# Hidden FFN tile transposed by DMA, down projection one section later, part of the causal mask in spare contraction rows

**Profile.** How to read it: one execution, slowest core, us unless ns; L and a number is a source line. 1 busy time by engine, 2 the same in 40 slices (tenths; PEclk the granted TensorE clock), 3 DMA queues, 4 the chain that set the end, 5 groups by cost and what they waited for, 6 DMA issues and landing times. The chain is left out here.

```text
span 1724.8 us, 45975 instructions
## 1 busy us (share of the span) xinstructions
PE 1604.0 (93%) x15430; PEld 1305.7 (76%) x15430; DVE 1442.1 (84%) x3097; ACT 1352.3 (78%) x3145; POOL 1142.5 (66%) x1873
## 2 busy tenths in 40 slices
PE   3699999999999999999999999999999999999985
PEld 2577777777778778777777877877777787787763
DVE  5288888888888888888888888888888888888884
ACT  2388888888788888888878888888888888888873
POOL 3567667676776766767677677676666767766632
PEclk9899999999999999999999999999999999999997
DMA  3322232223223223222322322322332232232210
GB/s 119 108 96 84 93 102 97 87 95 111 82 85 111 84 90 106 89 95 94 108 88 84 111 84 87 108 85 95 99 102 89 88 111 84 84 111 84 86 41 13
DMA packets 116600, 158.31 MB, mean 92 GB/s; under 512 B 14608, under 2 KB 66960, under 8 KB 116368
## 3 DMA queue, kind: packets, MB, share of 16 engines
q1 hardware_dynamic: 115088, 155.24, 27.3%
q10 hardware_dynamic: 1280, 0.14, 0.1%
HBM read 37.88 MB, written 16.78 MB: 32 GB/s over the span
## 5 line engine op out<-in xcount | busy, mean ns | idle before, releaser
L818 DVE TENSOR_REDUCE row_max<-psum 128x8 f32<-128x1024 f32 x256 | 311.6, 1217 | 19.4 <-PE psum L477 19.0
L690 ACT ACTIVATE s_low<-psum,row_max 128x128 f32<-128x128 f32 x1024 | 279.1, 400 | 0.3 <-DVE row_max L818 0.3
L697 ACT ACTIVATE prob_t<-psum 128x1024 f32<-128x1024 f32 x256 | 271.6, 1061 | 2.1
L487 PE MATMUL psum<-ident,s_low 128*128 128x128 f32 x2048 | 265.3, 272 | 0.7 <-ACT s_low L682 0.7
L995 POOL TENSOR_TENSOR ln<-ln,minus_half 128x1 f32<-128x1 f32 x128 | 70.2, 549 | 256.4 <-DVE ln L867 256.4
L487 PEld LDWEIGHTS psum<-ident,s_low 128*128 128x128 f32 x2048 | 230.7, 141 | 2.4 <-issue 1.1
L477 PE MATMUL psum<-k_stk,q_stk 128*128 128x256 f32 x1024 | 210.9, 328 | 0.0
L705 ACT ACTIVATE th<-psum,sm 128x512 f32<-128x512 f32 x256 | 179.7, 702 | 18.7 <-PE psum L578 17.8
L578 PE MATMUL psum<-wg_t,xq_t 128*128 128x512 f16 x512 | 154.0, 382 | 42.1 <-ACT x_f L715 22.8
L477 PEld LDWEIGHTS psum<-k_stk,q_stk 128*128 128x128 f32 x1024 | 158.4, 190 | 37.0 <-DMA k_stk<-k_t 0.3
L846 DVE TENSOR_TENSOR h<-gu,psum 128x512 f32<-128x512 f32 x256 | 175.8, 687 | 8.9
(11 more groups left out here) (112 smaller groups left out, 3682.8 us busy)
## 6 DMA issues: line engine op xcount, KB each, us to landing
k_stk<-k_t SPq DMA_DIRECT2D x384, 128.0 KB, 2.3
q_stk<-q_t SPq DMA_DIRECT2D x192, 256.0 KB, 2.5
c_in<-in_ctx SPq DMA_DIRECT2D x64, 256.0 KB
x_in<-in_x SPq DMA_DIRECT2D x64, 256.0 KB
out<-y SPq DMA_DIRECT2D x128, 128.0 KB
g_nat<-in_L_ffn_w_gate SPq DMA_DIRECT2D x1, 1024.0 KB, 8.6
g_nat<-in_L_ffn_w_up SPq DMA_DIRECT2D x1, 1024.0 KB, 11.0
g_nat<-in_L_ffn_w_down SPq DMA_DIRECT2D x1, 1024.0 KB, 12.9
```

The lines of the kernel that those rows point to most:

```text
L487: last = nc.tensor.transpose(S_B[half][:, n * P:(n + 1) * P], s_low[:, HPC * half + n, :], ident[:, :])
L690: last = nc.scalar.activation(s_low[:, HPC + n, :], S_B[1][:, n * P:(n + 1) * P], ACT.Identity, bias=row_max[:, HPC + n:HPC + n + 1])
L697: nc.scalar.activation(prob_t[:, HPC * half:HPC * (half + 1), :].rearrange("p h k -> p (h k)"), S_B[half], ACT.Exp).then_inc(p_ok[half], 1)
L818: nc.vector.tensor_reduce(out=row_max[:, HPC * half:HPC * (half + 1)], in_=S_B[half].rearrange("p (h k) -> p h k", k=P), axis=AX.X, op=ALU ...
```

**Timings so far.**

| | us |
|---|---|
| median of 3 runs (lowest to highest) | 1727.05 (1724.25 to 1727.05) |
| the profiled execution: its time, its span | 1726.53, 1724.8 |
| TensorE (PE) busy in the span | 1604.0 (93%) |
| VectorE (DVE) busy | 1442.1 (84%) |
| ScalarE (ACT) busy | 1352.3 (78%) |
| GpSimd (POOL) busy | 1142.5 (66%) |
| DMA engines, mean busy share | about 0.3 |

**Reference program.**

```python
def _mha(querys, keys, values, Wq, bq, Wk, bk, Wv, bv, Wo, bo):      # 16 heads of 16, causal
    scores = jnp.einsum('bhqd,bhkd->bhqk', q, k) / jnp.sqrt(jnp.float32(HEAD_DIM))
    scores = jnp.where(causal, scores, jnp.float32(-jnp.inf))
    weights = jax.nn.softmax(scores, axis=-1)
    ...
def _bitlinear(x, w):          # rows to 8-bit integers, weights to -1, 0, 1
    return jnp.einsum('bsi,oi->bso', _act_quant(x), _weight_quant(w))
def _L0_ffn_ref(x, w_gate, w_up, w_down):
    gate = jax.nn.silu(_bitlinear(x, w_gate))
    up = _bitlinear(x, w_up)
    return _bitlinear(gate * up, w_down)
x = x + jnp.tanh(g_xattn[0]) * _L0_xattn_ref(_layernorm(x, axis=-1), ctx_1024, ctx_1024, ...)
x = x + jnp.tanh(g_ffn[0]) * _L0_ffn_ref(_layernorm(x, axis=-1), ...)
```

**Patch.** The hidden tile goes through a transposing DMA, issued first in each section on SyncE's queue, into one of two buffers; the down projection takes it one section later. The 1536 is no longer subtracted by an eviction: a ninth matmul adds -1536 times the column sums of the down weights. The spare contraction rows hold the mask of keys 0 to 31 (an identity in the keys, the masked value in the queries), so that the mask matmul writes 96 of 128 columns a head. The transposed inputs go to the bank of up instead of that of gate. The residual rows and the row factors of the result are kept in rings of four. The order of the steps on each engine is new.

```diff
-MASKED = -1e30
+MASKED = -2.0 ** 100
...
+                    nc.gpsimd.affine_select(out=k_rows, in_=k_rows.bitcast(F32), compare_op=ALU.not_equal, fill=1.0, base=FREE,
+                                            pattern=[[0, 4 * HB * DC], [STEP, P]], channel_multiplier=-1).then_inc(vz, 1)
+                    nc.gpsimd.affine_select(out=q_rows, in_=q_rows.bitcast(F32), compare_op=ALU.is_ge, fill=MASKED, base=FREE,
+                                            pattern=[[0, 2 * HB * DC], [STEP, P]], channel_multiplier=-1).then_inc(vz, 1)
...
+                for k in range(IC):
+                    last = nc.tensor.matmul(bank(4)[0:1, 0:D], ones16[:, :], wd_t[:, k, :], start=k == 0, stop=k == IC - 1)
+                last.then_inc(sum_mm, 1)
...
-        IN_T, B6, B7 = bank(4), bank(6), bank(7)
+        IN_T, B6, B7 = bank(5), bank(6), bank(7)
...
+                def hidden_t(c):                       # SyncE
+                    sp.wait_ge(hq_ok, c.tile(3))
+                    wait(sp, dn_mm, c.tile(5))
+                    sp.dma_start_transpose(h_t[:, (c.t - 3) % 2, :, :], hq[:, :]).then_inc(ht_ld, 16)
...
-                        nc.tensor.matmul(S_B[half][:, b * BANK:(b + 1) * BANK], ident_b[:, :],
-                                         causal[:, :].unsqueeze(1).to_broadcast((P, 4, P)),
+                        late = S_B[half][:, b * BANK:(b + 1) * BANK].rearrange("p (h k) -> p h k", k=P)[:, :, PAIR_HD:P]
+                        nc.tensor.matmul(late, ident_b[:, :],
+                                         causal[:, PAIR_HD:P].unsqueeze(1).to_broadcast((P, 4, P - PAIR_HD)),
...
-                    pe.wait_ge(hq_ok, c.tile(3))
+                    pe.wait_ge(ht_ld, 16 * c.tile(4))
                     for k in range(IC):
-                        last = nc.tensor.transpose(T16[:, k * P:(k + 1) * P], hq[:, k * P:(k + 1) * P], ident16[:, :])
-                    last.then_inc(h_tr, 1)
-
-                def down(c):
-                    pe.wait_ge(ht_ok, c.tile(3))
-                    for k in range(IC):
-                        last = nc.tensor.matmul(DOWN, h_t[:, k * P:(k + 1) * P], wd_t[:, k, :], start=k == 0, stop=k == IC - 1)
+                        nc.tensor.matmul(DOWN, h_t[:, c.t % 2, k, :], wd_t[:, k, :], start=k == 0, stop=False)
+                    last = nc.tensor.matmul(DOWN, offset_row[:, :], wd_sum[:, :], start=False, stop=True)
                     last.then_inc(dn_mm, 1)
...
-                def hidden_t(c):                       # ScalarE
-                    act.wait_ge(h_tr, c.tile(3))
-                    nc.scalar.activation(h_t[:, :], T16, ACT.Copy, bias=-ROUND16).then_inc(ht_ok, 1)
```

More of the change, by code:

```diff
@@ L36, in flamingo_block @@
     STEP = P // PAIR_HD
+    FREE = 3
+    RING = 4
     HB = HEADS // (2 * DC)
@@ L91, in flamingo_block @@
         o_t = sb("o_t", [P, 2, DC, P], F32R)
+        offset_row = sb("offset_row", [P, P], F16)
+        wd_sum = sb("wd_sum", [P, D], F16)
         row_max = sb("row_max", [P, HEADS])
         row_rcp = sb("row_rcp", [P, HEADS])
-        x1 = sb("x1", [P, 2, D])
+        x1 = sb("x1", [P, RING, D])
+        y_f = sb("y_f", [P, RING])
         xq_t = sb("xq_t", [P, DC, P], F16)
@@ L102, in flamingo_block @@
         sm = sb("sm", [P, 2, 16])
-        (X_MAX, X_SCALE, X_RCP, X_FACTOR, G_FACTOR, H_OWN, H_MAX, H_SCALE, H_RCP, H_FACTOR, Y_FACTOR) = range(11)
+        (X_MAX, X_SCALE, X_RCP, X_FACTOR, G_FACTOR, H_OWN, H_MAX, H_SCALE, H_RCP, H_FACTOR) = range(10)
         def row(scales, parity, column):
@@ L131, in flamingo_block @@
         g_ev = sem("g_ev")
+        rows0 = sem("rows0")
+        sum_mm, sum_ok = sem("sum_mm"), sem("sum_ok")
         setup = ExitStack()
@@ L143, in flamingo_block @@
         bv_b = tmp("bv_b", [P, DC, P])
+        ones16 = tmp("ones16", [P, 1], F16)
         with nc.Block() as block:
@@ L202, in _ @@
                 for n in range(2):
-                    nc.gpsimd.memset(k_stk[n][:, :, :, :, :, :].bitcast(F32), 0.0)
-                    nc.gpsimd.memset(q_stk[n][:, :, :, :, :].bitcast(F32), 0.0)
+                    nc.gpsimd.memset(k_stk[n][:, :, :, :, :, :].bitcast(F32), 0.0).then_inc(vz, 1)
+                    nc.gpsimd.memset(q_stk[n][:, :, :, :, :].bitcast(F32), 0.0).then_inc(vz, 1)
                 nc.gpsimd.memset(v_sb[:, :, :, :, HD:VW], 0.0).then_inc(vz, 1)
-                pool.wait_ge(vz, 1)
+                pool.wait_ge(vz, 5)
                 nc.gpsimd.memset(v_sb[:, :, :, :, HD:HD + 1], 1.0).then_inc(vz, 1)
-                pool.wait_ge(vz, 2)
+                for n in range(2):
+                    k_rows = k_stk[n][:, :, :, :, :, :].rearrange("p a h c s k -> p (a h c s) k")
+                    q_rows = q_stk[n][:, :, :, :, :].rearrange("p h c s q -> p (h c s) q")
+                    nc.gpsimd.affine_select(out=k_rows, in_=k_rows.bitcast(F32), compare_op=ALU.not_equal, fill=1.0, base=FREE,
+                                            pattern=[[0, 4 * HB * DC], [STEP, P]], channel_multiplier=-1).then_inc(vz, 1)
+                    nc.gpsimd.affine_select(out=q_rows, in_=q_rows.bitcast(F32), compare_op=ALU.is_ge, fill=MASKED, base=FREE,
+                                            pattern=[[0, 2 * HB * DC], [STEP, P]], channel_multiplier=-1).then_inc(vz, 1)
+                nc.gpsimd.memset(offset_row[:, :], 0.0)
+                nc.gpsimd.memset(wd_sum[:, :], 0.0)
+                nc.gpsimd.memset(ones16[:, :], 1.0).then_inc(rows0, 1)
+                pool.wait_ge(rows0, 1)
+                nc.gpsimd.memset(offset_row[0:1, :], -ROUND16).then_inc(rows0, 1)
+                pool.wait_ge(vz, 10)
+                pool.wait_ge(rows0, 2)
             @block.tensor
@@ L243, in _ @@
                     last.then_inc(g_tr, 1)
+                pe.wait_ge(g_ev, 3)
+                pe.wait_ge(rows0, 2)
+                for k in range(IC):
+                    last = nc.tensor.matmul(bank(4)[0:1, 0:D], ones16[:, :], wd_t[:, k, :], start=k == 0, stop=k == IC - 1)
+                last.then_inc(sum_mm, 1)
             @block.vector
@@ L296, in _ @@
                 dve.wait_ge(g_ev, 3)
+                dve.wait_ge(sum_mm, 1)
+                dve.wait_ge(rows0, 2)
+                nc.vector.tensor_copy(wd_sum[0:1, :], bank(4)[0:1, 0:D]).then_inc(sum_ok, 1)
+                dve.wait_ge(sum_ok, 1)
         setup.close()
@@ L312, in flamingo_block @@
         hq = sb("hq", [P, INNER], F16)
-        h_t = sb("h_t", [P, INNER], F16)
+        h_t = sb("h_t", [P, 2, IC, P], F16)
         y = sb("y", [P, 2, D])
@@ L357, in flamingo_block @@
             sem(n) for n in ("h_own", "h_row_max", "h_row_scale", "h_row_rcp", "h_row_factor", "y_factor"))
-        hq_ok, h_tr, ht_ok = sem("hq_ok"), sem("h_tr"), sem("ht_ok")
+        hq_ok, ht_ld = sem("hq_ok"), sem("ht_ld")
         dn_mm, y_ok = sem("dn_mm"), sem("y_ok")
@@ L389, in __init__ @@
                 self.ffn = 2 <= t < N_SEQ + 2
-                self.down = 3 <= t < N_SEQ + 3
+                self.flip = 3 <= t < N_SEQ + 3
+                self.down = 4 <= t < N_SEQ + 4
                 self.ahead = 0 <= t + 1 < N_SEQ
@@ L439, in store @@
                 def store(c):
-                    sp.wait_ge(y_ok, c.tile(3))
-                    sp.dma_start(out[c.t - 3], y[:, 1 - c.s, :]).then_inc(y_st[1 - c.s], 32)
+                    sp.wait_ge(y_ok, c.tile(4))
+                    sp.dma_start(out[c.t - 4], y[:, c.s, :]).then_inc(y_st[c.s], 32)
+                def hidden_t(c):
+                    sp.wait_ge(hq_ok, c.tile(3))
+                    wait(sp, dn_mm, c.tile(5))
+                    sp.dma_start_transpose(h_t[:, (c.t - 3) % 2, :, :], hq[:, :]).then_inc(ht_ld, 16)
                 def body(c):
+                    if c.flip:
+                        hidden_t(c)
                     if c.s == 0:
@@ L515, in out_proj @@
                     pe.wait_ge(ot_lo, c.tile(1))
-                    wait(pe, y_ok, c.tile(3))
+                    wait(pe, y_ok, c.tile(4))
                     n = 0
@@ L531, in inputs_t @@
                         src, done = xn, xn_tr
-                    if c.ffn:
-                        pe.wait_ge(xqt_ok, c.tile(2))
+                    wait(pe, gu_ok[1], c.tile(3))
                     for ic in range(DC):
@@ L571, in gate_up @@
                         wait(pe, h_ok[1], c.tile(3))
-                        if c.projects:
-                            pe.wait_ge(ctx_cp if c.s == 0 else xn_cp, c.pair(0))
                     else:
@@ L576, in gate_up @@
                     for dst, w in ((GATE, wg_t), (UP, wu_t)):
+                        if half == 0 and dst is UP and c.projects:
+                            pe.wait_ge(ctx_cp if c.s == 0 else xn_cp, c.pair(0))
                         for ic in range(DC):
@@ L580, in gate_up, with down @@
                     last.then_inc(gu_mm[half], 1)
-                def hidden_t(c):
-                    wait(pe, y_ok, c.tile(4))
+                def down(c):
+                    wait(pe, y_ok, c.tile(5))
```

(136 more changed lines are left out.)

3 lines of the change are left out of this document (removed).

**Effect.** The edit saved 5.0% of the run time.

The changed kernel takes 1640.32 us (median; 1640.27 to 1641.3), the kernel before 1727.05 us: a ratio of 0.9503, 95% interval 0.9487 to 0.9519. 87 us were gained where 59 had been forecast.

What follows compares the result with a forecast made beforehand. The prediction took TensorE's work to set the pace, with VectorE close behind; some 60% of about 101 us removable was expected, 64 us, and setup and tail add 5: 1727 - 64 + 5 = 1668 us, range 1632 to 1712.

Steps and rivals of the forecast that it cites:

- The forecast gain, 59 us: Whole kernel: 64 us gained in steady pairs, less 5 us for setup and tail, from 1727 to 1668 us.
- TensorE sets the pace: Steady pair of sections: TensorE busy 25.78 of 26.60 us, so its work sets the pace, VectorE close behind at 23.27.
- 100.6 us net: TensorE: transposes (79.3 us) and a quarter of the mask matmul (38.2) leave, a ninth down matmul (16.9) comes.
- The prediction named the wait of the down matmuls for ScalarE's eviction: Down projection: its matmuls used to wait for ScalarE's eviction of the hidden tile, 130.9 us, which goes away.
- The worry: Odd sections: one row-scale step behind the 1.2 us reduction of the hidden tile may delay the next quantised tile.
- VectorE loses nothing: VectorE: keeps all its work, 51 instructions a pair, with 3.33 us of a pair idle.
- 1.58 us a pair: VectorE: most it could give back, 3.33 us idle less 1.75 us of gaps between instructions; 101 us in all.
- some 60%: Steady pairs: expected share of the possible gain, 64 us, as two nearly full engines exchange tiles all the time.
- ScalarE has room: ScalarE: not near full in a steady pair, and loses the 130.9 us eviction of the hidden tile.
- The transposing transfer stays hidden behind a section: SyncE's queue: 256 KB have about 13 us to land; even four times a spread's 2.5 us would stay hidden.
- the feared case: Transposing transfer: 14 us with its queue paces every tile, giving 1832 us; chance of ending slower in any way 0.16.
- Setup and tail cost 5 us: Start and end of the kernel: fills of spare rows, the weight sum and a longer tail add an estimated 5 us.

**Why the prediction was right about the direction and short in the size.**

The main cause: the kernel before was not at the pace of TensorE's columns, although TensorE was busy for 97% of a steady stretch. It was held by waits between engines: in 1300 us the weight loads of the down projection waited 35.2 us for the hidden tile that ScalarE evicted, and the gate and up matmuls 19.1 us for the copy of the inputs and 14.7 us for the hidden product. With all its columns kept (the whole mask, and matmuls of zeros in place of the transposes), but the hidden tile transposed by DMA, the down projection a section later and the steps in the new order, the kernel took 1674.0 us: some 52 of the 87 us came without one column less. The remaining 34 us came from the columns. The new order and bank on the kernel before took 1726.2 us, no gain at all. There the chain of waits ran in even sections from gate and up through ScalarE's tanh and its eviction of the hidden tile to the down projection, all in one section; in odd sections TensorE waited for ScalarE's shift of the scores, with the down projection behind it and not ahead. The changed kernel with the old order and bank took 1698.3 us, a gain of 28 us with the fewer columns in it: there TensorE waited for VectorE and for the copy of the inputs, and idled for 0.65 us a section where the changed kernel idles for 0.23.

The forecast gain, 59 us, lay as near to the 87 as it did by luck. Its only source was the work taken off TensorE, which by itself gave 34 us, and the 52 us from the order and the removed link, for which it had no term, made up for that.

Point by point:

- *TensorE sets the pace, so its removed work counts: transposes and a quarter of the mask out, a ninth down matmul in, 100.6 us net.* The step was mis-sized and incomplete. The rows of groups hold a part of each matmul that overlaps its neighbours: the mask's group lost 27.3 us and not 38.2, and eight transposes of 128 columns stream in about 0.43 us, 54 us over the kernel and not 79 (an estimate from 53 ns for 128 columns, by the mask's 380 and 327 ns). TensorE's busy time fell by 0.52 us a section, 67 us in all. Put back, those columns (68 us of streaming) cost only 34 us. The reason, as the chain of the changed kernel suggests: for 3.9 us of an even section it runs through VectorE, and columns that fit in beside that cost nothing. The Trainium skill (Perfetto Trace Analysis, Identifying the Most-Contended Engine) calls the busy share of matmuls a poor measure of how near TensorE is to its limit, because they are pipelined. The trace agrees: 97% busy before, and the same columns fitted into 12.26 us a section instead of 12.70.
- *The new order of steps, the new bank and the removed wait for the eviction: no term in the sum.* This is the step that failed. The prediction named the wait of the down matmuls for ScalarE's eviction and put no price on it, and of the order it had only a worry. Together they gave the 52 us. In the changed kernel the old order and bank cost 58 us; the bank accounts for 17 of these (1681.2 us with the new bank and the old order). Of TensorE's 0.82 us of idle time in a pair (0.41 a section), which the prediction left aside, only 0.19 were left with every column kept. The worry, row scales behind the reduction of the hidden tile in odd sections, came to nothing: TensorE waited 0.5 us in 1300 us for the quantised tile.
- *VectorE loses nothing and limits the gain to 1.58 us a pair; some 60% of it is taken.* The bound held: a pair went from 25.41 to 24.00 us, 1.41 us. The 60% was a guess, and too low. The bound had been worked out from 26.60 us, which is more than a pair, but over 1300 us it comes out the same: 3.24 us idle in a pair of 25.41, less 48 gaps of 34 ns. Only 1.00 us of the 1.41 came out of this idle time; the rest is busy time, which fell from 1442.1 to 1418.8 us for the same work, and the bound had no place for that.
- *ScalarE has room.* It does: an activation of the eviction's size put back into every section of the changed kernel cost 1.2 us. By this the eviction hurt as a link between two steps of TensorE, not by its busy time.
- *The transposing transfer stays hidden behind a section.* It did: it landed after 3.2 us and was waited for only at the last tile; the feared case, a transfer longer than a section that paces every tile, did not occur.
- *Setup and tail cost 5 us.* About 4: 128 sections of 0.70 us less are 90 us, and 87 were measured.

Left open: the transpose by DMA, the down projection one section later and the rings always came together, so how much of the 52 us needs each of them was not tried. In the run of the kernel before with the new order, the places of the transposes and of the down projection were chosen once; others might have gained something. The new way of the hidden tile with all columns kept and the old order was not run either.

**What to carry to other kernels.**

A busy share of 97% doesn't say that an engine's work sets the pace; put its columns back as work that nobody waits for, and the time tells what they cost and what the waits cost. A link through a second engine and back inside one section (transpose, eviction, next matmul) can be worth removing even where both engines look either full or free, but the steps then have to be put in order anew: here the new order and bank alone were worth 0 us, the rest of the change without them 28 us, and both together 87. And the cost of columns is read from the difference between two widths of the same matmul, not from a share of the group's time; even so it is a bound here, as 34 of 68 us showed.

**What the runs showed of the hardware.**

The transposing DMAs land almost as soon as plain transfers of the same 256 KB (3.2 against 2.8 us) but occupy the DMA engines for longer. The queue's lines before and after (packets, MB, share of 16 engines):

```profile
q1 hardware_dynamic: 115088, 155.24, 27.3%
```

```profile
q1 hardware_dynamic: 250256, 188.81, 41.7%
```

33.6 MB more took 213 us more of the 16 engines (41.7% of 1639.6 less 27.3% of 1724.8 us), 6.3 us for a MB where the traffic of before took 3.0, and each transpose adds 1056 packets. The figure is not fixed: with the old order and bank the same bytes and packets took 38.6% of 1695.5 us, 5.5 us for an added MB. With the engines busy for less than half of the time, TensorE waited for a transpose only at the last tile.
